# A post-norm decoder layer on one core: cross scores of a batch as one step over four score banks, and the start and end of the attention rearranged

### Which function is being tuned?

```python
# x (16,100,256), ctx (16,361,256); post-norm decoder layer
x = layernorm(x + self_attention(x))           # 16 heads of 16, rotary on q and k, softmax, out projection
x = layernorm(x + cross_attention(x, ctx))     # 16 heads of 64, below
x = layernorm(x + expert_ffn(x))               # 14 experts, one per row, below

# cross attention
scores = einsum('bhsk,bhtk->bhst', Q, K) / sqrt(64)
allowed = (t <= s) & (t < source_seq_len[b])   # causal and padding: only the first 100 keys count
attn = softmax(where(allowed, scores, -1e6))
out = concat(einsum('bhst,bhtv->bhsv', attn, V)) @ WO + bO

# experts
logits = x @ router_w                          # (1600, 14)
e, weight = argmax(logits), max(softmax(logits))
out = (gelu(x @ w1[e] + b1[e]) @ w2[e] + b2[e]) * weight
```

### Which lines change?

- A cross score step now covers a whole batch: it waits for the exponentials of the previous pair to be done, writes the masks of all four banks, and then the 32 score matmuls. Before, a step was half of that, on two banks, and waited for the pair before the previous one.
- The list of steps is new throughout (self attention runs further ahead of cross attention; `vb` and `wr_sum` come earlier); only its end is shown.
- The small loads (`less`, `token_id`, eight pieces of the V bias, the router weights `Wr`) are issued before the list of steps instead of at `c_load.5`.
- The emptying of the table chunks starts one batch later.
- The load of the early rows of two experts is issued before the expert weights instead of after six of them.
- The one-hot matrices of tiles 10 and 11 are made on GpSimd, those of tile 12 on VectorE; the `insert` matmuls are six steps instead of two.
- `fill` steps and `FILL` add 15 transposing matmuls on the identity whose results nothing reads.
- The ScalarE instruction that touches Gelu for the first time (`warm`) comes after the copies of the first two blocks instead of ahead of them.

```diff
+FILL = 3
 STEPS: ...
-gate.5 rank.5 added.x.12 place.5 rT.12 id.12 rT_out_a.12 stats.x.12 logits.12 scatter.10 hot.5 scatter.11
-logits_out.12 insert.5 top.6 choose.6 count.6 rstd.x.12 scale.6 ln.x.12 gate.6 rank.6 place.6 scatter.12 hot.6
-insert.6
+rstd.x.11 logits.11 o_hi.x.15.1 ln.x.11 o_lo.x.15.1 logits_out.11 wo.12 top.5 scale.5 choose.5 count.5 gate.5 rank.5
+added.x.12 insert.0.4 place.5 id.12 insert.1.4 fill.3 rT.12 fill.2 stats.x.12 hot_p.5 rT_out_a.12 logits.12 fill.3
+logits_out.12 rstd.x.12 top.6 insert.0.5 choose.6 count.6 scatter.10 insert.1.5 scale.6 ln.x.12 rank.6 scatter.11
+gate.6 place.6 scatter.12 hot_v.6 insert.0.6 insert.1.6 fill.4
...
 # SyncE: ahead of the list of steps
-                def load_late():
-                    for dst, src in ((less[:, :], c_less), (token_id[:, :], c_token)):
...
+                for dst, src in ((less[:, :], c_less), (token_id[:, :], c_token)):
+                    sp.dma_start(dst, src).then_inc(route_in, 16)
...
+                sp.dma_start(Wr[:, :, :], router_w.rearrange("(c p) e -> p c e", p=P), allow_slow_non_contiguous=True).then_inc(route_late_in, 16)
...
                     elif kind == "c_load":
                         load_c(n)
-                        if n == 5:
-                            load_late()
...
 # SyncE: behind the list of steps, ahead of the expert weights
+                for k in range(Y2S):
+                    wait(scattered[k], 16 * len(range(k, INSERT_FROM, Y2S)))
+                wait(*ln_done.at(("ln", "s", INSERT_FROM)))
+                for e in range(INSERTED):
+                    sp.dma_start(xs[:, 1 + e, :], rows[CAP * e:CAP * e + P, 0:D]).then_inc(early_in, 16)
...
 # ScalarE
-                        if side == "s" and c == 1 and 1 <= b <= CAP // P:
-                            empty(b - 1)
+                        if side == "s" and c == 1 and 2 <= b <= CAP // P + 1:
+                            empty(b - 2)
...
 # TensorE
+                    elif kind == "fill":
+                        wait(*copy_of(units[-1]))
+                        for _ in range(n):
+                            pe.matmul(pt_bank[:, 0:P], ident[:, :], ident[:, :], start=True, stop=True)
...
-                            if p >= 2:
-                                wait(*exp_ready.at(("exp",) + pairs[p - 2] + (1,)))
-                            two = sc_bank[p % 2 * 2:p % 2 * 2 + 2]
+                            if p:
+                                wait(*exp_ready.at(("exp",) + pairs[p - 1] + (1,)))
+                            four = [sc_bank[(p + q) % 2 * 2 + u] for q in range(2) for u in range(2)]
...
-                            for u in range(2):
-                                pe.matmul(two[u][0:T, 0:UW].rearrange("p (h t) -> p h t", h=UH), ident_neg[:, :],
+                            for ps in four:
+                                pe.matmul(ps[0:T, 0:UW].rearrange("p (h t) -> p h t", h=UH), ident_neg[:, :],
                                           mask_b[:, b % 2, :].unsqueeze(1).broadcast_to([T, UH, T]), start=True, stop=False, skip_group_check=True)
-                            for h in range(UH):
-                                for u in range(2):
-                                    r = slice(u * DK, (u + 1) * DK)
+                            for q in range(2):
+                                for h in range(UH):
+                                    for u in range(2):
+                                        r, m = slice(u * DK, (u + 1) * DK), q * UH + h
...
 # the expert stage
+        for _ in range(FILL):
+            pe.matmul(y_bank[1][:, 0:P], ident[:, :], ident[:, :], start=True, stop=True)
...
     def _(act):
-        act.activation(warm[:, :], ident[0:1, 0:1], ACT.Gelu)
...
         for n in range(INSERTED):
             take_x(n)
+        act.activation(warm[:, :], ident[0:1, 0:1], ACT.Gelu)
```

More of the change, by code:

```diff
@@ L92 @@
[L92 to L126, removed]
@@ new lines @@
+vb_lo.0 pv.s.1.1 o_hi.s.1.1 inv.s.2.0 exp.s.2.1.0 norm.s.2.0.0 o_lo.s.1.1 V_out_v.1.0 norm.s.2.0.1 turn.s.2.0.0
+V_out_v.1.1 exp.s.2.1.1 move.1.0.1 out.0 copy_v.s.2.0.0 move.1.1.1 v.3 added.s.0 inv.s.2.1 stats.s.0 turn.s.2.0.1
+norm.s.2.1.0 vb.0 copy_a.s.2.0.1 v_out.3 norm.s.2.1.1 rstd.s.0 ln.s.0 x_load.4 turn.s.2.1.0 vb_out.0 wr_sum.0
+copy_a.s.2.1.0 scores.s.3.0 wr_sum_out.0 turn.s.2.1.1 max.s.3.0.0 yT.0 copy_a.s.2.1.1 max.s.3.0.1 cT.3 bias.x.0
+yT_out_a.0 c_load.5 max.s.3.1.0 pv.s.2.1 cT_hi.3 max.s.3.1.1 exp.s.3.0.0 xT.4 cT_lo.3 bias.s.4 v.4 o_hi.s.2.1
@@ new lines @@
+exp.s.3.0.1 o_lo.s.2.1 v_out.4 out.1 exp.s.3.1.0 inv.s.3.0 norm.s.3.0.0 added.s.1 K.1.0 stats.s.1 norm.s.3.0.1
+xT_hi.4 exp.s.3.1.1 xT_lo.4 rstd.s.1 turn.s.3.0.0 K_out_v.1.0 qk.4 copy_a.s.3.0.0 inv.s.3.1 ln.s.1 norm.s.3.1.0
+x_load.5 turn.s.3.0.1 qk_out.4 norm.s.3.1.1 yT.1 copy_a.s.3.0.1 scores.s.4.0 yT_out_v.1 bias.x.1 rot.4 turn.s.3.1.0
+Q.0.0 copy_a.s.3.1.0 max.s.4.0.0 max.s.4.0.1 exp.s.4.0.0 turn.s.3.1.1 max.s.4.1.0 Q.0.1 Q_out_v.0.0 exp.s.4.0.1
+max.s.4.1.1 copy_v.s.3.1.1 xT.5 rot_sum.4 exp.s.4.1.0 pv.s.3.1 bias.s.5 inv.s.4.0 Q_out_v.0.1 norm.s.4.0.0
@@ new lines @@
+o_hi.s.3.1 v.5 xT_hi.5 o_lo.s.3.1 norm.s.4.0.1 exp.s.4.1.1 xT_lo.5 turn.s.4.0.0 v_out.5 out.2 copy_v.s.4.0.0 qkT.4
+inv.s.4.1 added.s.2 norm.s.4.1.0 turn.s.4.0.1 qkT_out_a.4 stats.s.2 qk.5 norm.s.4.1.1 copy_a.s.4.0.1 keys_v.5
+rstd.s.2 turn.s.4.1.0 qk_out.5 Q.0.2 copy_a.s.4.1.0 ln.s.2 rot.5 x_load.6 turn.s.4.1.1 Q_out_a.0.2 yT.2 scores.s.5.0
+bias.x.2 copy_v.s.4.1.1 rot_sum.5 Q.0.3 max.s.5.0.0 max.s.5.0.1 exp.s.5.0.0 max.s.5.1.0 pv.s.4.1 max.s.5.1.1
+yT_out_a.2 Q_out_v.0.3 exp.s.5.0.1 v.6 qkT.5 v_out.6 o_hi.s.4.1 inv.s.5.0 xT.6 exp.s.5.1.0 qkT_out_v.5 norm.s.5.0.0
@@ new lines @@
+o_lo.s.4.1 K.1.1 keys_v.6 norm.s.5.0.1 xT_hi.6 exp.s.5.1.1 xT_lo.6 bias.s.6 turn.s.5.0.0 K_out_v.1.1 out.3
+copy_a.s.5.0.0 inv.s.5.1 scores.x.0.0 norm.s.5.1.0 added.s.3 stats.s.3 norm.s.5.1.1 rstd.s.3 turn.s.5.0.1
+max.x.0.0.0 qk.6 copy_a.s.5.0.1 mask.1 exp.x.0.0.0 ln.s.3 max.x.0.0.1 x_load.7 turn.s.5.1.0 max.x.0.1.0 yT.3
+exp.x.0.0.1 bias.x.3 copy_v.s.5.1.0 yT_out_v.3 turn.s.5.1.1 max.x.0.1.1 K.1.2 exp.x.0.1.0 inv.x.0.0 qk_out.6
+norm.x.0.0.0 copy_v.s.5.1.1 exp.x.0.1.1 Q.1.0 norm.x.0.0.1 K_out_v.1.2 rot.6 turn.x.0.0.0 Q_out_a.1.0 Q.1.1
@@ new lines @@
+inv.x.0.1 rot_sum.6 norm.x.0.1.0 norm.x.0.1.1 pv.s.5.1 Q_out_a.1.1 scores.s.6.0 copy_v.x.0.0.0 o_hi.s.5.1 o_lo.s.5.1
+turn.x.0.0.1 max.s.6.0.0 v.7 copy_a.x.0.0.1 max.s.6.0.1 exp.s.6.0.0 max.s.6.1.0 turn.x.0.1.0 K.1.3 v_out.7
+copy_v.x.0.1.0 exp.s.6.0.1 max.s.6.1.1 turn.x.0.1.1 K_out_v.1.3 qkT.6 copy_a.x.0.1.1 pv.x.0.0 inv.s.6.0 qkT_out_v.6
+exp.s.6.1.0 norm.s.6.0.0 Q.1.2 keys_v.7 move.2.0.1 norm.s.6.0.1 o_hi.x.0.0 exp.s.6.1.1 o_lo.x.0.0 turn.s.6.0.0
+Q_out_v.1.2 pv.x.0.1 copy_a.s.6.0.0 inv.s.6.1 norm.s.6.1.0 turn.s.6.0.1 o_hi.x.0.1 move.2.1.1 scores.x.1.0
@@ new lines @@
+copy_a.s.6.0.1 o_lo.x.0.1 norm.s.6.1.1 turn.s.6.1.0 max.x.1.0.0 V.2.0 copy_a.s.6.1.0 mask.2 exp.x.1.0.0 max.x.1.0.1
+max.x.1.1.0 turn.s.6.1.1 max.x.1.1.1 V.2.1 exp.x.1.0.1 V_out_v.2.0 copy_v.s.6.1.1 move.2.0.2 exp.x.1.1.0 Q.1.3
+inv.x.1.0 V_out_v.2.1 norm.x.1.0.0 move.2.1.2 norm.x.1.0.1 exp.x.1.1.1 turn.x.1.0.0 Q_out_v.1.3 pv.s.6.1 inv.x.1.1
+scores.s.7.0 copy_a.x.1.0.0 norm.x.1.1.0 o_hi.s.6.1 turn.x.1.0.1 o_lo.s.6.1 norm.x.1.1.1 max.s.7.0.0 xT.7
+copy_a.x.1.0.1 cT.4 max.s.7.0.1 bias.s.7 xT_hi.7 c_load.6 turn.x.1.1.0 cT_hi.4 max.s.7.1.0 pv.x.1.0 exp.s.7.0.0
@@ new lines @@
+copy_v.x.1.1.0 cT_lo.4 turn.x.1.1.1 move.3.0.2 xT_lo.7 o_hi.x.1.0 V.3.0 max.s.7.1.1 copy_a.x.1.1.1 o_lo.x.1.0
+exp.s.7.0.1 pv.x.1.1 exp.s.7.1.0 v.8 inv.s.7.0 move.3.1.2 V_out_v.3.0 norm.s.7.0.0 qk.7 move.3.0.3 v_out.8
+norm.s.7.0.1 exp.s.7.1.1 turn.s.7.0.0 o_hi.x.1.1 qk_out.7 scores.x.2.0 copy_a.s.7.0.0 inv.s.7.1 o_lo.x.1.1
+norm.s.7.1.0 rot.7 norm.s.7.1.1 turn.s.7.0.1 max.x.2.0.0 wo.0 copy_a.s.7.0.1 mask.3 exp.x.2.0.0 max.x.2.0.1
+max.x.2.1.0 max.x.2.1.1 exp.x.2.0.1 rot_sum.7 turn.s.7.1.0 added.x.0 V.3.1 exp.x.2.1.0 inv.x.2.0 copy_v.s.7.1.0 id.0
@@ new lines @@
+norm.x.2.0.0 stats.x.0 norm.x.2.0.1 turn.s.7.1.1 V_out_a.3.1 rT.0 copy_v.s.7.1.1 exp.x.2.1.1 rstd.x.0 qkT.7
+move.3.1.3 rT_out_v.0 turn.x.2.0.0 qkT_out_v.7 logits.0 pv.s.7.1 ln.x.0 keys_p.8 logits_out.0 out.4 inv.x.2.1
+copy_a.x.2.0.0 keys_v.9 norm.x.2.1.0 turn.x.2.0.1 added.s.4 o_hi.s.7.1 v.9 copy_a.x.2.0.1 o_lo.s.7.1 norm.x.2.1.1
+stats.s.4 turn.x.2.1.0 scores.s.8.0 copy_a.x.2.1.0 v_out.9 rstd.s.4 pv.x.2.0 max.s.8.0.0 max.s.8.0.1 exp.s.8.0.0
+turn.x.2.1.1 move.4.0.3 max.s.8.1.0 cT.5 V.4.0 copy_v.x.2.1.1 c_load.7 cT_hi.5 ln.s.4 o_hi.x.2.0 cT_lo.5 exp.s.8.0.1
@@ new lines @@
+x_load.8 o_lo.x.2.0 yT.4 bias.x.4 yT_out_v.4 pv.x.2.1 max.s.8.1.1 exp.s.8.1.0 inv.s.8.0 K.2.0 V_out_v.4.0
+norm.s.8.0.0 move.4.1.3 exp.s.8.1.1 norm.s.8.0.1 turn.s.8.0.0 K_out_v.2.0 xT.8 copy_a.s.8.0.0 bias.s.8 scores.x.3.0
+inv.s.8.1 xT_hi.8 o_hi.x.2.1 norm.s.8.1.0 xT_lo.8 o_lo.x.2.1 norm.s.8.1.1 turn.s.8.0.1 max.x.3.0.0 qk.8
+copy_a.s.8.0.1 mask.4 exp.x.3.0.0 max.x.3.0.1 max.x.3.1.0 turn.s.8.1.0 max.x.3.1.1 wo.1 exp.x.3.0.1 copy_v.s.8.1.0
```

(61 more changed lines are left out.)

251 lines of the change are left out of this document (88 added, 163 removed).

### What did one profiled run look like?

The page is one execution under the profiler, slowest core; times in us unless marked ns, Lnnn a source line. Parts: engine busy times, 40 slices in busy tenths (PEclk is TensorE's granted clock), DMA queues, the critical chain, the costliest instruction groups (busy, mean ns, idle before and its releaser), DMA issues. The chain is left out here.

```text
span 524.1 us, 12561 instructions
## 1 busy us (share of the span) xinstructions
PE 472.1 (90%) x4396; PEld 406.3 (78%) x4396; DVE 343.4 (66%) x963; ACT 307.1 (59%) x1405; POOL 212.6 (41%) x295
## 2 busy tenths in 40 slices
...
GB/s 161 197 163 58 148 217 19 263 70 37 114 186 224 34 50 156 191 70 166 21 194 160 21 52 165 18 56 10 33 33 14 249 375 110 333 373 374 143 25 17
DMA packets 43321, 69.45 MB, mean 132 GB/s; under 512 B 12199, under 2 KB 33432, under 8 KB 42539
## 3 DMA queue, kind: packets, MB, share of 16 engines
...
q10 hardware_dynamic: 926, 25.83, 13.0%
...
## 5 line engine op out<-in xcount | busy, mean ns | idle before, releaser
L1054 ACT ACTIVATE probs<-bank,neg_max 100x100 f32<-100x100 f32 x512 | 170.1, 374 | 19.5 <-DVE neg_max L1180 9.4
L958 POOL TENSOR_TENSOR probs<-probs,row_inv 100x400 f32<-100x400 f32 x128 | 111.8, 893 | 105.8 <-DVE row_inv L1185 105.7
L1054 ACT ACTIVATION_READ_ACCUMULATOR probs<-bank,neg_max 100x1 f32 x512 | 121.2, 237 | 0.0
L1180 DVE TENSOR_REDUCE neg_max<-bank 100x4 f32<-100x400 f32 x128 | 68.6, 565 | 15.6 <-PE bank L1528 7.9
L1539 PE MATMUL bank<-ident,probs 100*100 100x100 f32 x512 | 68.7, 257 | 6.6 <-POOL probs L958 4.3
L1539 PEld LDWEIGHTS bank<-ident,probs 100*100 100x100 f32 x512 | 50.5, 131 | 19.3 <-POOL probs L958 8.3
L1192 DVE COPY probsT<-bank 100x400 f32<-100x400 f32 x68 | 38.7, 569 | 25.6 <-PE bank L1539 23.0
L1063 ACT COPY probsT<-bank 100x400 f32<-100x400 f32 x60 | 29.9, 498 | 39.0 <-PE bank L1539 36.0
L1429 PE MATMUL bank<-yT,W_Q 128*128 128x250 f32 (+1 forms) x224 | 50.1, 366 | 1.3 <-DVE yT L1104 0.5
L1355 PE MATMUL bank<-cT_h,W_K 128*128 128x250 f32 (+1 forms) x224 | 46.5, 292 | 3.7 <-DVE cT_l L1118 2.2
L1355 PE MATMUL bank<-W_O,oX_h 128*125 128x256 f32 (+1 forms) x224 | 43.9, 296 | 1.1 <-DVE oX_l L1202 1.1
...
## 6 DMA issues: line engine op xcount, KB each, us to landing
...
```

Source lines behind the costliest of these rows:

```text
L958: probs_ready.mark(pool.tensor_tensor(v, v, r, ALU.mult), step)
L1054: i = act.activation(probs[:, k % SLOTS, w], sc_bank[p % 2 * 2 + u][0:T, w], ACT.Exp, bias=neg_max[:, k % SLOTS, h:h + 1], accum_out=row_s ...
L1180: max_ready.mark(dve.tensor_reduce(neg_max[:, k % SLOTS, :], src, AX_X, ALU.max, negate=True), step)
```

### How long did it take before?

| what | value |
|---|---|
| time of the profiled execution | 526.03 us |
| its span | 524.1 us |
| TensorE busy | 472.1 us, 90% of the span |
| VectorE busy | 343.4 us, 66% |
| ScalarE busy | 307.1 us, 59% |
| GpSimd busy | 212.6 us, 41% |
| exponentials on ScalarE (L1054) | 512 instructions, 374 ns mean, 170.1 us in all |
| maxima on VectorE (L1180) | 128 instructions, 565 ns mean |
| mask matmuls (L1523) | 64, 333 ns mean |
| cross score matmuls (L1528) | 512, 258 ns mean |

### What was predicted before the run?

The prediction took TensorE to bound the kernel from about 80 us to the end of attention, with the gain in holes. Sum: 527.25 - 13 (holes and clock) + 3 (cross-step loop), about 517 us, range 509 to 524.

### What happened to the run time?

Change in run time: +0.67%.

The changed kernel took 531.38 us (median of 12 runs, 525.95 to 533.73) against 527.11 us of the kernel before beside it (12 runs, 524.43 to 529.07): ratio 1.0067, 95% interval 1.0038 to 1.0096. The forecast was 517 us.

A forecast was written before the change was run, and what follows sets the result against it.

The forecast's parts named there:

- There only its own work counts, and the change removes none of it: Middle stretch, TensorE busy 39.09 of 40 us: masks and score matmuls keep their numbers, so the four-bank step brings perhaps 1 us.
- The router weights: Wait of 6.4 us ahead of the sum of the router weights: closed by issuing them early, plus about 1 us of clock.
- The handover: Handover to the experts: about 1.3 us from Gelu, some 2 us from the clock, perhaps 2 us from shorter insertion waits.
- Gelu's first touch: On the last chain ahead of the copy releasing the first expert matmuls: 1.28 us, hidden behind that copy, about 1.3 us gained.
- some 2 us of clock: At the handover, work at clock 0.50 and 0.64: fill matmuls and earlier early rows should give back some 2 us.
- shorter insertion: At the handover to the experts: shorter waits for the insertion give back perhaps 2 us more.
- The loop of the cross step: Cross steps wait for all exponentials of the previous pair: loop of about 9 us a batch without overlap, 3 us lost.
- the strongest way to a slower kernel: Each of 16 cross steps idles TensorE 1.3 us more: 21 us lost, end near 538 us; chance of slower 0.08.

### Why was the prediction wrong?

**The main cause.** The new list of steps ate the slack of small transfers. With the cross step back in its two-bank form, the new list took 536.83 us and the old list 515.71: the list alone (the order, and which engine makes which copy) costs 21 us. Self attention runs further ahead in the new list, so a tile of x rows is normed, its slot loaded anew and the new rows transposed within 7.5 us (31 us from load to transposition before), and a move of values is needed back at once. Both go through SyncE's queue in order, beside writes of 1935 KB on ScalarE's queue that empty the expert table. TensorE waited 9.3 us for them (3.8 us for the move, 3.1 and 2.4 us for x rows) and ran some 10 us of the stretch from 100 to 200 us at half clock.

What shows it: with ten of the thirteen writes left out the changed kernel took 520.48 us instead of 531.38, with a fifth slot for x rows 524.14 us, with both 517.45 us. The old list took 515.71 us with all writes and 515.17 us without the ten, so no cost of theirs is seen where the list leaves room. The two waits differ in kind. The move waited for a write: SyncE needed 4.20 us to issue it, 3.8 us behind the write, and with the ten writes left out no move took longer than 0.90 us to issue. The longest wait for x rows was mostly the list's own: it was 3.1 us with the writes and 2.7 without the ten (the shorter one fell from 2.4 to 0.5 us).

These waits are not the whole loss. In the first 100 us TensorE is busy for 74.70 us in the changed kernel, against 80.37 in the kernel before with nothing but the small loads issued early; what the list loses there was not followed up.

The Trainium skill, DMA: Bandwidth & Descriptors, section "Issuing engines are not separate DMA queues", says that transfers issued by different engines run on the same 16 DMA engines and interleave. The trace fits the first half: a move of values on SyncE's queue, issued 3.8 us after a write on ScalarE's, took 5.98 us. It shows no turns taken here: from 136 to 142 us all 45 packets on record (1.98 MB) are the write's, though SyncE issued two context loads at 137.47 and 138.56 us. The same page, section "Rules for kernel authors", advises to issue a DMA early and to wait for it late. The trace agrees with that too: 31 us between issue and use left no wait for tile 8, 3.4 us left one of 3.1 us.

**The step that failed** was "There only its own work counts, and the change removes none of it". The forecast judged the middle of the kernel by the old list's busy share, 39.09 of 40 us. That share belongs to a list in which TensorE waited for no load of x rows from 120 to 330 us. A list that is new throughout has to be read for the distance between each load and its first use; the forecast costed the list at nothing and kept the old fullness. The runs showed in its place that the list alone costs 21 us with two-bank steps; in the changed kernel, from 100 to 300 us TensorE's busy time fell from 193.6 to 185.9 us.

**The router weights** (forecast: 6.4 us of wait and 1 us of clock) were right in kind and somewhat small: issuing the small loads early, alone, brought 9.3 us (526.03 to 516.72). In the changed kernel the hole is closed as well (8.63 us of work from 70 to 80 us, instead of 3.53), but the list lost more than that gain.

**The handover** (forecast: 1.3 us for Gelu's first touch, some 2 us of clock, perhaps 2 us of shorter insertion) came out smaller. From the end of the last output projection to the first expert matmul 12.4 us became 11.7 (431.69 to 444.05, and 436.84 to 448.56 us). From there to the end of the span 80.1 us became 78.7, and around that matmul the clock was 1.00 instead of 0.50 and 0.64. That is about 2 us of the 5, in one trace each; the timed runs with the old list can't tell it from nothing (515.71 against 516.72 us with the small loads alone). Gelu's first touch is off the last chain, but that chain now runs through a scatter of rows (4.03 us) and the load of rows behind it (2.82 us), up to 453.01 us.

**The loop of the cross step** (forecast: 3 us lost, and 21 us as the strongest way to a slower kernel) had the wrong sign in this list. With the cross scores put back into two steps in the same list the kernel took 536.83 us, 5.5 us more. TensorE's waits ahead of the transpositions of the probabilities were 6.6 us before and 6.5 us after: softmax was not the new limit. The forecast named a slower outcome but not its cause; the two-bank form is slower in this list by busy time (476.6 us against 470.0) and not by longer waits, and why was not followed up. What the four-bank step does in the old list no run shows.
